# A graph-attention layer: two node tiles share one gather of 128 rows

### Which function is being tuned?

```python
xn = _layernorm(x, axis=-1)
h = xn @ W_layer.T + b_layer                 # 6250 x 256
a1, a2 = h @ w_a1.T + b_a1, h @ w_a2.T + b_a2
row, col = edge_index[0], edge_index[1]      # src, dst; 100000 each, src is random
v = leaky_relu(a1[row] + a2[col], 0.01)
ev = exp(v - segment_max(v, row)[row])
att = ev / segment_sum(ev, row)[row]
out = segment_sum(att[:, None] * h[col], row)  # a weighted sum of gathered rows of h
x = x + out + mix(xn)
x = x + slice_attention(_layernorm(x))
```

### What was edited?

Items come in pairs of 528 groups, 33 columns of 128 slots. The first item of a pair has 16 columns of its own and the shared column, the second takes its last column out of the buffer of the first and has 16 gathers of its own. The slots of a node tile of odd number carry codes shifted by 125 rows, so that one column can hold slots of both tiles; a shift per item (second_half, shared_half) is subtracted when rows are marked. A tile whose slots do not fit its place goes on into further pairs. The loop's body covers six items where it covered three.

```diff
-CH = Q * 128
-CHG = CH // GS
-ITEMS = T + (E + NB * T * (GS - 1) // 1) // CH
+PQ = 2 * Q - 1
+PAIR = PQ * 128 // GS
+OWN_G, SHARED_G = (Q - 1) * 128 // GS, 128 // GS
+REACH = OWN_G + SHARED_G
+MOST_G = (E + NB * T * (GS - 1)) // GS
+FULL = T // 2
+ITEMS = 2 * (FULL + min(FULL, MOST_G // (REACH + 1)) + max(0, MOST_G - FULL * (REACH + 1)) // PAIR)
 U = 3
-TAIL = T % U or U
-ITEMS += (TAIL - ITEMS) % U
-DUMP = ITEMS * CHG
+LU = 2 * U
...
+TAIL = T % LU or LU
+ITEMS += (TAIL - ITEMS) % LU
+DUMP = ITEMS // 2 * PAIR
...
+MIN_ROUNDS, MAX_ROUNDS = (T - TAIL) // LU, (ITEMS - TAIL) // LU
+SURE = LU * (MIN_ROUNDS - 1)
...
-                    step(dve.scalar_tensor_tensor(srcf, tile_f, -float(R), srcf, ALU.mult, ALU.add))
+                    step(dve.tensor_scalar(tile_i, srcf, 0.5 / R, 0.25 / R - 0.5, ALU.mult, ALU.add))
+                    step(dve.scalar_tensor_tensor(srcf, tile_i, -2.0 * R, srcf, ALU.mult, ALU.add))
...
-                    step(dve.tensor_scalar(chunks_i, bank[6][:, 0:T], 1.0 / CHG, 0.5 - 0.5 / CHG, ALU.mult, ALU.add))
-                    step(dve.tensor_copy(chunks, chunks_i))
-                    step(dve.tensor_scalar(chunks, chunks, 1.0, None, ALU.max))
+                    count = bank[6][:, 0:T].rearrange("p (t w) -> p w t", w=2)
+                    items_of, start_of = (ap.rearrange("p (t w) -> p w t", w=2) for ap in (chunks, base_of))
+                    step(dve.tensor_scalar(blocks_i, count[:, 0], 1.0 / PAIR, 0.5 - 0.5 / PAIR, ALU.mult, ALU.add))
+                    step(dve.tensor_copy(full, blocks_i))
+                    step(dve.tensor_scalar(full, full, 1.0, -1.0, ALU.max, ALU.add))
+                    step(dve.scalar_tensor_tensor(rest_g, full, -float(PAIR), count[:, 0], ALU.mult, ALU.add))
+                    step(dve.tensor_scalar(odd_end, rest_g, float(REACH), None, ALU.is_gt))
+                    step(dve.tensor_scalar(second_at, rest_g, float(OWN_G), None, ALU.max))
+                    step(dve.scalar_tensor_tensor(second_at, odd_end, float(PAIR), second_at, ALU.mult, ALU.max))
+                    step(dve.tensor_tensor(blocks_2, second_at, count[:, 1], ALU.add))
+                    step(dve.tensor_scalar(blocks_i, blocks_2, 1.0 / PAIR, 0.5 - 0.5 / PAIR, ALU.mult, ALU.add))
+                    step(dve.tensor_copy(blocks_2, blocks_i))
+                    step(dve.scalar_tensor_tensor(blocks_2, odd_end, 1.0, blocks_2, ALU.add, ALU.max))
+                    step(dve.scalar_tensor_tensor(items_of[:, 0], full, 2.0, odd_end, ALU.mult, ALU.add))
+                    step(dve.scalar_tensor_tensor(items_of[:, 1], blocks_2, 2.0, odd_end, ALU.mult, ALU.subtract))
+                    step(dve.tensor_scalar(items_of[:, 0], items_of[:, 0], 1.0, None, ALU.add))
+                    step(dve.tensor_scalar(items_of[:, 1], items_of[:, 1], -1.0, None, ALU.add))
                     step(dve.tensor_tensor_scan(begun, ones[:, 0:T], chunks, 0.0, ALU.mult, ALU.add))
                     step(dve.tensor_tensor(base_of, begun, chunks, ALU.subtract))
-                    step(dve.scalar_tensor_tensor(goff, base_of[0:NS], float(CHG), bank[7][0:NS, 0:T], ALU.mult, ALU.add))
+                    step(dve.tensor_scalar(start_of[:, 0], start_of[:, 0], PAIR / 2.0, None, ALU.mult))
+                    step(dve.scalar_tensor_tensor(second_at, full, float(PAIR), second_at, ALU.mult, ALU.add))
+                    step(dve.tensor_tensor(start_of[:, 1], start_of[:, 0], second_at, ALU.add))
+                    step(dve.tensor_tensor(goff, base_of[0:NS], bank[7][0:NS, 0:T], ALU.add))
...
+                        step(dve.tensor_copy(item_half, item_row))
+                        step(dve.tensor_scalar(item_half, item_half, 1, None, ALU.bitwise_and))
+                        step(dve.tensor_scalar(second_half, item_half, float(R), None, ALU.mult))
+                        by_pair = item_row.rearrange("p (b w) -> p w b", w=2)
+                        step(dve.tensor_tensor(shared_half, by_pair[:, 1], by_pair[:, 0], ALU.is_equal))
+                        step(dve.scalar_tensor_tensor(shared_half, shared_half, 1024.0,
+                                                      second_half.rearrange("p (b w) -> p w b", w=2)[:, 1], ALU.mult, ALU.add))
+                        step(dve.tensor_scalar(in_use, iota_r[0:1, 0:MAX_ROUNDS], float(LU), float(TAIL), ALU.mult, ALU.add))
                         step(dve.tensor_scalar(in_use, in_use, begun[0:1, T - 1:T], None, ALU.is_lt))
                         step(dve.tensor_reduce(scal[:, 0:1], in_use, AX, ALU.add))
                         step(dve.tensor_copy(rounds, scal[:, 0:1]))
...
+            FRESH = [Q, Q - 1]
...
-                    view = groups[0:DUMP].rearrange("g w -> (g w)").rearrange("(c p f) -> c p f", p=128, f=2 * Q)
-
-                    def load(i, u):
+                    view = groups[0:DUMP].rearrange("(b g) w -> b (g w)", g=PAIR)
+
+                    def load(i, pair, odd, u):
 
                         sp.wait_ge(s_score, 3 * i)
-                        sp.dma_start(item[:, u, :], view[bass.ds(i, 1)].rearrange("c p f -> (c p) f")
-                                     ).then_inc(item_in[u], 16)
+                        at = REACH * 2 * GS if odd else 0
+                        own = view[bass.ds(pair, 1), at:at + OWN_G * 2 * GS].rearrange("b (p f) -> (b p) f", p=128)
+                        sp.dma_start(item[:, u, 0:2 * (Q - 1)], own).then_inc(item_in[u], 16)
+                        at = OWN_G * 2 * GS
+                        shared = view[bass.ds(pair, 1), at:at + SHARED_G * 2 * GS].rearrange("b (p f) -> (b p) f", p=128)
+                        with nc.allow_non_contiguous_dma(reason="one slot a partition"):
+                            sp.dma_start(item[:, u, 2 * (Q - 1):2 * Q], shared).then_inc(item_in[u], 16)
...
-                    def gather(k, u):
+                    def gather(k, j):
+                        u, n, odd = j % U, 2 * k + j // U, j % 2
                         for part, (freed, gathered) in enumerate(((half_used, half_gathered), (used, rest_gathered))):
-                            pool.wait_ge(freed[u], k + 1)
-                            pool.wait_ge(marked, 2 * (U * k + u) + part)
+                            pool.wait_ge(freed[u], n + 1)
+                            pool.wait_ge(marked, 2 * (LU * k + j) + part)
                             if part == 0:
-                                pool.wait_ge(item_in[u], 16 * (k + 1))
+                                pool.wait_ge(item_in[u], 32 * (n + 1))
                             pool.tensor_tensor(mark, iota_r[0:1, 0:1], iota_r[0:1, 0:1], ALU.add).then_inc(marked, 1)
-                            for q in PARTS[part]:
+                            for q in range(PARTS[part][0], min(PARTS[part][-1] + 1, FRESH[odd])):
                                 pool.indirect_dma_start(
...
-                    def sum_edges(i, u, of):
+                    def sum_edges(i, u, odd, of):
 
                         for qs in of:
                             pe.wait_ge(s_w, Q * i + (qs[-1] + 1))
                             for q in qs:
+                                at = u if q < FRESH[odd] else (u - 1) % U
                                 mm = pe.matmul(bank[bAgg][0:R, 0:D + 1], P[:, u, q, :],
-                                               Gt[:, u, q * TW:q * TW + D + 1], start=q == 0, stop=q == Q - 1)
+                                               Gt[:, at, q * TW:q * TW + D + 1], start=q == 0, stop=q == Q - 1)
...
-                    def mark_rows(i, u, k):
-
-                        dve.wait_ge(item_in[u], 16 * (k + 1))
+                    def mark_rows(i, j, k):
+
+                        u, n, odd = j % U, 2 * k + j // U, j % 2
+                        codes = item[:, u, :].rearrange("p (q w) -> p q w", w=2)[:, :, 1:2]
+                        dve.wait_ge(item_in[u], 32 * (n + 1))
                         dve.wait_ge(s_rows, i)
-                        dve.tensor_copy(local, item[:, u, :].rearrange("p (q w) -> p q w", w=2)[:, :, 1:2].to_broadcast(
-                            [128, Q, 2])).then_inc(s_local, 1)
+                        if odd:
+                            dve.tensor_scalar(local[:, Q - 1:Q], codes[:, Q - 1:Q].to_broadcast([128, 1, 2]),
+                                              shared_half[:, bass.ds(U * k + j // 2, 1)], None, ALU.subtract).then_inc(s_base, 1)
+                        dve.tensor_scalar(local[:, 0:FRESH[odd]], codes[:, 0:FRESH[odd]].to_broadcast([128, FRESH[odd], 2]),
+                                          second_half[:, bass.ds(i, 1)], None, ALU.subtract).then_inc(s_local, 1)
+                        if odd:
+                            dve.wait_ge(s_base, 7 + U * k + j // 2)
                         dve.wait_ge(s_local, i + 1)
...
-                    def scores(i, u, k, part):
-
-                        rows = Gt[:, u, :].rearrange("p (q w) -> p q w", q=Q)
+                    def scores(j, k, part):
+
```

(109 more changed lines are left out.)

2 lines of the change are left out of this document (1 added, 1 removed).

### What did one profiled run look like?

How to read it: one execution, slowest core, us unless ns; L and a number is a source line. 1 busy time by engine, 2 the same in 40 slices (tenths; PEclk the granted TensorE clock), 3 DMA queues, 4 the chain that set the end, 5 groups by cost and what they waited for, 6 DMA issues and landing times. The chain is left out here.

```text
span 1648.9 us, 27110 instructions
## 1 busy us (share of the span) xinstructions
PE 1402.1 (85%) x8248; PEld 1071.3 (65%) x8248; DVE 1307.0 (79%) x3969; ACT 674.2 (41%) x1882; POOL 1102.6 (67%) x1196
## 2 busy tenths in 40 slices
PE   5399989975788898888888888888988888888898
PEld 3277767764466666666666666666666666666587
DVE  8899989972588878888888888888788888876344
ACT  0144433330354545555555455445455555442100
POOL 1068888886777777777777777777777777760000
PEclk9599999995599989989989899999899899899799
DMA  9011112113444444444444444444444444440672
GB/s 233 8 55 48 48 42 66 48 45 96 107 124 123 125 125 123 124 123 124 124 119 126 122 125 125 125 124 126 123 125 123 123 119 124 124 109 13 184 217 83
DMA packets 106335, 180.09 MB, mean 109 GB/s; under 512 B 29198, under 2 KB 77709, under 8 KB 106189
## 3 DMA queue, kind: packets, MB, share of 16 engines
q0 software_dynamic: 44384, 113.26, 26.7%
q1 hardware_dynamic: 45391, 44.28, 10.0%
q10 hardware_dynamic: 16414, 20.81, 3.7%
HBM read 142.98 MB, written 35.29 MB: 108 GB/s over the span
## 5 line engine op out<-in xcount | busy, mean ns | idle before, releaser
L1047 POOL DMA_INDIRECT big<-node_table,rest x850 | 819.1, 964 | 245.5 <-issue 231.9
L1132 PE MATMUL psum<-big 128*125 128x257 f32 x1700 | 455.5, 428 | 71.4 <-DVE big L1655 71.3
L1132 PEld LDWEIGHTS psum<-big 128*125 128x125 f32 x1700 | 356.3, 215 | 142.3 <-DVE big L1655 78.3
L1281 ACT ACTIVATE rest<-big,rest 128x125 f32<-128x125 bf16 x850 | 268.4, 490 | 125.7 <-DVE rest L1603 125.7
L1655 DVE TENSOR_SCALAR big<-big,rest 128x125 f32<-128x125 bf16 x850 | 173.0, 298 | 0.0
L327 POOL DMA_INDIRECT edge_groups<-rest x112 | 143.3, 1280 | 27.2 <-issue 21.8
L1610 DVE TENSOR_REDUCE rest<-rest 128x125 f32<-128x2125 f32 x50 | 118.3, 2367 | 33.6 <-ACT rest L1281 33.6
L1272 ACT COPY big<-psum 125x1024 bf16<-125x1024 bf16 x150 | 103.7, 763 | 9.5 <-PE psum L1109 9.5
L1153 PE MATMUL psum<-rest,big 128*125 128x512 f32 x208 | 99.8, 602 | 0.0
L1167 PE MATMUL psum<-big 125*128 125x512 f32 x208 | 97.9, 593 | 0.0
L339 POOL TENSOR_TENSOR big<-rest 125x256 f32<-125x256 f32 x50 | 51.1, 1022 | 57.1 <-ACT rest L598 56.1
(11 more groups left out here) (399 smaller groups left out, 2628.9 us busy)
## 6 DMA issues: line engine op xcount, KB each, us to landing
big<-node_table,rest POOLq DMA_INDIRECT x850
slice_weights<-rest ACTq DMA_DIRECT2D x51, 252.0 KB, 3.0
big<-slice_weights SPq DMA_DIRECT2D x50, 252.0 KB, 3.6
node_table<-big SPq DMA_DIRECT2D x50, 126.0 KB
normalised_turned<-big SPq DMA_DIRECT2D x50, 125.0 KB
rest<-normalised_turned SPq DMA_DIRECT2D x50, 125.0 KB, 2.4
out_dram<-rest ACTq DMA_DIRECT2D x50, 125.0 KB
X<-in_x_dram SPq DMA_DIRECT2D x1, 5600.0 KB
```

The lines of the kernel that those rows point to most:

```text
L1047: pool.indirect_dma_start(Gt[:, u, q * TW:(q + 1) * TW], None, table, bass.IndirectOffsetOnAxis(ap=item[:, u, 2 * q:2 * q + 1], axis=0)).t ...
L1132: mm = pe.matmul(bank[bAgg][0:R, 0:D + 1], P[:, u, q, :], Gt[:, u, q * TW:q * TW + D + 1], start=q == 0, stop=q == Q - 1)
L1281: act.activation(V[:, :, q], O[:, u, q, 0:R], ACT.Copy, scale=score[:, u, q:q + 1]).then_inc(s_v, 1)
```

### What were the times without the change?

| | before |
|---|---|
| time, median of 3 runs | 1655.5 us (1653.13 to 1656.52) |
| the profiled execution: time, span | 1650.67 us, 1648.9 us |
| busy share of the span | PE 85%, PEld 65%, DVE 79%, ACT 41%, POOL 67% |
| gathers (L1047, POOL) | x850, 819.1 us busy, 964 ns each, idle before them 245.5 us, of it issue 231.9 |
| sums of edges (L1132, PE) | x1700, 455.5 us busy, idle before them 71.4 us, of it 71.3 behind DVE L1655 |
| stretch 1040 to 1240 us, busy of 200 us | PE 176.01, DVE 165.87, ACT 100.11, POOL 154.50 |

### Did it help?

Faster: a run takes 1.1% less time than it did.

The changed kernel took 1633.12 us (median of four executions), the kernel before 1654.32 us (four executions). The ratio is 0.9891, 95% interval 0.9867 to 0.9915: about 18 us, or 1.1%, faster; the medians lie 21 us apart. The forecast was 1665 us, range 1648 to 1692, so it was wrong in direction and outside its range.

A forecast was written before the change was run, and what follows sets the result against it. The prediction took the ring of DVE and PE as the limit, so fewer gathers gain nothing; 5 to 6 us of loop DVE work and 5 us of setup add about 10 us, giving 1665 us, range 1648 to 1692.

The forecast's parts named there:

- The ring of DVE and PE sets the pace, not the gathers: Loop: DVE and PE waiting on each other bound the time; removing 25 gathers, 31 us of POOL time, only widens a lead.
- a lead of 6.4 us at the end: End of loop: the last gather was issued by 1479.32 us, 6.4 us before the last scores began.
- The added DVE work lies in the ring and costs 5 to 6 us: Loop: two more small DVE subtractions in every second item, about 0.22 us for 25 items, 5 to 6 us added.
- 23 further setup steps cost 5 us: Setup: some 23 further small dependent DVE steps at 214 ns each, 5 us, most on a nearly full DVE.
- The strongest way to the other side is 1634 us, 31 us of gathers less 10 added: Loop: POOL's pace holds the ring unseen by idle times, giving 1634 us; no own chance, faster overall 0.2.
- A further round of six items near 1790 us: Loop: a tile pair needing over 528 groups adds six items of 20 to 23 us; held less likely than fitting.

### Why was the prediction wrong?

The main cause of the outcome: the kernel before stood against two limits of nearly the same length, and the change moved both. One is the stream of gathers, which POOL issues without a pause from 394 to 1479 us. The other is the ring of DVE and PE, which wait for each other in every item, and in which the granted clock of TensorE fell from 2.4 to 1.2 GHz around the sums of more than half of the items. The stream's length is seen when the ring is made fast by extra transposes in PE's waits: 1649.9 us with 34 gathers to a pair, 1618.7 with 33. The ring's length is seen when the gathers are cut from 17 to 12 an item, with the waits of PE as they were: 1655.2 us with the DVE work of before, 1626.1 with that of the change. The ring is the later of the two in both kernels. It became shorter because the added DVE work left 9 of 40 items with a fall where there were 22, and the 25 gathers that went made room for it. Each part of the change alone gives nothing: fewer gathers with the old DVE work 1657.0 us, the new DVE work with all gathers 1660.6, in whose trace the clock fell as often as before and no gather was waited for. Together 1633.1, some 7 us above the later of its two limits.

- **"The ring of DVE and PE sets the pace, not the gathers": right for the kernel before, but only half of the account.** With the gathers cut from 17 to 12 an item the kernel before takes the same time, 1655.2 us. But the forecast read from a lead of 6.4 us at the end, and from no idle time before the scores, that the gathers were far from binding. Taken item by item in the trace, the smallest lead was 2.9 us, as in this item (its last gather, then its scores; start us, us):

```profile
1023.59 0.95 POOL L1047 DMA_INDIRECT big<-node_table,rest  x1 [0.30 <-issue]
...
1027.43 0.19 DVE L1603 TENSOR_SCALAR rest<-big,rest 128x9 f32<-128x9 f32 x1
```

A gather lands 1.9 us after its issue, so one microsecond was free. Removing 25 gathers did not speed the kernel up by itself, but without it a faster ring runs up against the gathers: in the kernel before with two more small DVE operations an item, eleven items went by without a fall, then DVE waited for gathers 26 times, 29.2 us, and the time was 1653.2 us.

- **"The added DVE work lies in the ring and costs 5 to 6 us": the step that failed, in sign and size.** An item without a fall did grow, from 20.28 to 20.44 us, 8 us over 49 items, not far from the forecast. But the items with a fall (over 21.3 us, called disturbed) went from 22 to 9 of 40. Thirteen items at 2.06 us each (22.34 less 20.28) are 27 us won, against 5 us lost in the 31 others (0.16 us each), and the loop became 22 us shorter. The rows that showed one item with sums of 5.48 us and the next with 8.24 were read as a fixed cost of the ring, and a change in the number of falls was put at nothing, without a reason. That number was the quantity that the change would move: with the added DVE work of the loop alone taken out again, 20 of 40 items had a fall and the time was 1657.0 us.

- **"23 further setup steps cost 5 us": mis-sized.** The first marks start 0.6 us later (420.35 against 419.79) in the traces of the two kernels, with 19 more DVE operations ahead of 420 us (579 to 598), and 2.6 us later in the mean of all traces with the new setup and without it. So the term was some 2 to 4 us too large.

- **"The strongest way to the other side is 1634 us, 31 us of gathers less 10 added": the right number for another reason.** That the measured 1633.1 us agrees is luck. It supposed that POOL's pace held the ring. With 825 gathers and the old DVE work the kernel took 1657.0 us while the gathers ran up to 21 us ahead; so POOL's pace did not hold it.

- **"A further round of six items near 1790 us": did not happen.** All pairs fitted, 825 gathers.

What brings the clock down: the fall comes in PE's wait for DVE just ahead of the sums (1.00 at 1022 us, 0.75 and then 0.50 in the next two microseconds, back at 1030 us). In the kernel before with a second set of transposes PE's two waits in an item became shorter, 0.4 to 0.6 us for 1.1 and 1.1 for 1.5; with the gathers cut to 12 an item no item of 40 was then disturbed, and the kernel took 1585.4 us where it took 1655.2 without the transposes. That the waits bring the falls is thereby shown. Why one item falls and the next, with the same waits, does not, is not. The Trainium skill, in "TensorE: Matmul & The Clock Gate", section "HAM oscillation — how this bites in real kernels", describes a kernel whose waits for DMA send the clock down tile after tile, and advises to arrange the loop so that PE stays warm. The run with the filled waits agrees, with no fall in 40 items, though the waits here are for DVE, 1.1 and 1.5 us, and only some items have a fall. The Trainium skill, in "TensorE: Matmul & The Clock Gate", section "What's actually happening", says that the chip watches activity in a window that the kernel's start does not reset. By that, which items are hit would hang on where the waits fall in time; no run here was made to test it. The length of an item alone does not fix the number of falls: 20.44 us gave 9 of 40 in the change, 20.45 us gave 22 with the 17th gather put back.

Left open: with the 17th gather put back the profiled execution had 22 of 40 items disturbed although its DVE work was that of the change and its gathers were never waited for. The trace shows one way in which gathers can act on the ring without a wait. In the fourteen traces, 253 small DVE operations (0.25 us or less as a rule) in the 40 items took at least 0.1 us longer than the median of their kind, and 246 of them began 0.4 to 0.7 us after the start of a gather on POOL; a fifth of all small operations begin there. The run with the 17th gather has the most, 45, and the change has 19. In these two traces ten items in a row, from the third on, agree within 0.05 us. Then, in the run with the 17th gather, the last small operation ahead of the marks falls onto a gather and takes 0.46 us (start us, us):

```profile
698.89 0.95 POOL L1093 DMA_INDIRECT big<-node_table,rest  x1 [0.30 <-issue]
...
699.38 0.46 DVE L1641 TENSOR_SCALAR rest<-rest 128x32 bf16<-128x32 int32 x1
```

In the change it begins later after its gather and takes 0.23 us:

```profile
699.86 0.95 POOL L1089 DMA_INDIRECT big<-node_table,rest  x1 [0.30 <-issue]
...
700.74 0.23 DVE L1637 TENSOR_SCALAR rest<-rest 128x32 bf16<-128x32 int32 x1
```

That item is 0.12 us longer (20.65 against 20.53), and the next one has a fall, which it has not in the change. That this shift brought the fall is likely from the order in time, and no run shows it.

### What carries over to other kernels?

Where a consumer never waits for its producer, look for the smallest lead between producer and consumer and set it against the landing time, item by item: two limits a microsecond apart look like one, and a change to either alone shows nothing. Where TensorE's sums take 5.48 us in one item and 8.24 in the next, take the clock as part of the ring before pricing work that is added to it: more work can shorten the loop, and a little more than that can lengthen it. It seems safer to fill PE's waits with harmless repeats than to trust an item's length: here that, with the 33 gathers, gave 1618.7 us against 1633.1 for the change.

### What did the runs show of the hardware that was not expected?

- About 0.2 us of DVE work in an item made the kernel 29 us faster (1655.2 to 1626.1 us with 12 gathers an item), and 0.4 us on top of the change made it 75 us slower (1633.1 to 1708.5). Most of both goes with the granted clock (0.93, 0.97, and 0.89 between 440 and 1240 us).
- 17 repeated transposes an item, about 1.2 us of PE time each time, did not lengthen an undisturbed item (20.23 us with and without) and took the kernel before with 12 gathers an item from 1655.2 to 1585.4 us.
- A small DVE operation that began 0.4 to 0.7 us after the start of a gather on POOL could take 0.1 us or more longer (246 of 253 such operations began there, in fourteen traces), and no wait shows it.
- The 825 or 850 gathers leave POOL at one in 1.26 us with no wait, and removing its 82 small mark operations gave 3 us, since the idle time beside them came back between the gathers. The Trainium skill, in "GPSIMD Engine Reference", section "Key points", calls this engine the only option for gather DMAs; by that, the stream cannot be moved to another engine. No run here tried it.
